# D*x written by VectorE into the y bank instead of transposed in by TensorE, and ScalarE's square of y behind the high half of mix

### What does this kernel compute?

```python
D_res = D[None, None, :, None] * padl(x)
xs = x * dt[..., None]
...
Y_diag = jnp.einsum('bhcij,bcjhd->bcihd', Gm * L, xs)
...
Y_off = jnp.einsum('bckhn,bchdn,bhck->bckhd', C, states, state_decay)
y = (Y_diag + Y_off).reshape(b, l + pad, NH, HD) + D_res
...
y = y * jax.nn.silu(gate)
yg = y.reshape(b, l, G, GROUP_SIZE)
var = jnp.mean(yg * yg, axis=-1, keepdims=True)
y = (yg * jax.lax.rsqrt(var + EPS)).reshape(b, l, DIN) * norm_w
return y @ out_proj_w.T
```

### What was edited?

D comes into SBUF as one value for each head, the same on all partitions (d_b), by way of a small tensor in DRAM. Right behind xs of a step VectorE multiplies the same transposed x by D and writes the product into ps_y, once y_sum of the step before has been taken out; the diagonal products then add to it. The dx tensor, GpSimd's products and TensorE's transposes of dx are gone. The y transposes, which overwrite ps_x, wait for that product instead of xs. ScalarE's square of y stands behind mix_hi instead of ahead of it. Semaphore declarations and counters are left out below.

```diff
@@ -91,6 +91,7 @@
 def layer_kernel(nc, x_in, w_xbc, w_dt, w_gate, w_out, w_base, w_routed, w_lora_b, params,
                  dt_bias, a_log, ident_in, tri_in, rows_rhs_in, rows_lhs_in, expert_ids, out):
     cum_dram = nc.dram_tensor("cum_rows", [HEADS, CUM_ROWS, SEQ], BF16, kind="Internal").ap()
+    d_dram = nc.dram_tensor("d_heads", [GROUPS, 2 * HT, P // HEAD_DIM], F32, kind="Internal").ap()
     with ExitStack() as ctx:
         def sb(name, shape, dt=F32):
             return ctx.enter_context(nc.sbuf_tensor(name, shape, dt))
...
@@ -360,6 +361,10 @@
         @block.sync
         def _(sp):
             sp.dma_start(part[:, :, :], x_in[0].rearrange("(c p) n -> p c n", p=P)).then_inc(x_loaded, 16)
+            with nc.allow_non_contiguous_dma("one D of each head"):
+                for q in range(P // HEAD_DIM):
+                    sp.dma_start(d_dram[:, :, q], params[1:GROUPS + 1, q * HEAD_DIM, PAR_D:PAR_D + 2 * HT]
+                                 ).then_inc(d_stored, 16)
             for dst, src in ((ident[:, :], ident_in), (tri[:, :], tri_in), (ids[:, :], expert_ids),
                              (lora_b[:, :, :], w_lora_b), (bias[:, :], dt_bias),
                              (alog_b[:, :], a_log.to_broadcast([P, HEADS])),
@@ -429,6 +434,9 @@
                     sp.dma_start(rows_lhs[rows, slot, :], mix_lo[0:P:2, 0, :]).then_inc(masks_in, 16)
 
             load_first(0)
+            sp.wait_ge(d_stored, 16 * 2)
+            sp.dma_start(d_b[:, :], d_dram.rearrange("g k q -> (g k q)").unsqueeze(0).to_broadcast([P, HEADS])
+                         ).then_inc(d_in, 16)
             for b in range(BATCH):
                 for i in range(2, len(FIRST_TILES)):
                     n = first_no(b, i)
@@ -608,7 +616,8 @@
                 pe.wait_ge(dt_a, b + 1)
                 a_all = y_off[:, :]
                 for c in range(CHUNKS):
-                    last = nc.tensor.matmul(ps_y[:, chunk(c)], a_all[:, chunk(c)], tri[:, :], start=True, stop=True)
+                    last = nc.tensor.matmul(ps_y[:, chunk(c)], a_all[:, chunk(c)], tri[:, :], start=(c == 0),
+                                            stop=(c == CHUNKS - 1), skip_group_check=True)
                 last.then_inc(cum_turned, 1)
                 nc.tensor.matmul(ps_x[:, :], tri[:, :], a_all, start=True, stop=True)
                 nc.tensor.matmul(ps_s[:, :], ones[:, :], a_all, start=True, stop=True).then_inc(cum_ready, 1)
@@ -648,20 +657,6 @@
                         nc.tensor.matmul(ps_s[:, :], c_keep[:, s % CHUNKS, :], state[:, :],
                                          start=True, stop=True).then_inc(yoff_ready, 1)
 
-                def open_sum(g, s):
-
-                    h, c = (s // CHUNKS) % 2, s % CHUNKS
-                    if s == CHUNKS:
-                        pe.wait_ge(dx_done, dx_no(b, g, HT))
-                    if s in (0, STEPS):
-                        pe.wait_ge(dx_done, dx_no(b, g, 2 * HT if s else 0))
-                    if not (isinstance(g, int) and g == 0 and s == 0):
-                        pe.wait_ge(ysum_done, gate_step(b, g, s - 1))
-                    for t in range(HT):
-                        nc.tensor.matmul(ps_y[:, chunk(t)], dx[:, h, t, chunk(c)], ident[:, :], is_transpose=True,
-                                         start=(t == 0), stop=False, skip_group_check=True)
-
-
                 pe.wait_ge(conv_done, first_no(b, HALF_0_TILES - 1) - b)
                 pe.wait_ge(cum_split, b + 1)
                 pe.wait_ge(cum_exps, 2 * b + 2)
@@ -670,7 +665,6 @@
                 open_step(0, 0)
                 for i in range(HALF_0_TILES, len(FIRST_TILES)):
                     first_tile(i)
-                open_sum(0, 0)
 
                 def body(g, last_group):
                     steps = LAST_TILE_STEPS if last_group else TILE_STEPS
@@ -689,6 +683,7 @@
 
                         pe.wait_ge(mix_lo_done, done(b, g, s))
                         pe.wait_ge(xs_lo_done, done(b, g, s))
+                        pe.wait_ge(seed_done, seed_no(b, g, s))
                         for j in range(HALF_HEADS):
                             cols = slice(j * HEAD_DIM, (j + 1) * HEAD_DIM)
                             for m, xx in ((mix_hi, xs_hi), (mix_hi, xs_lo), (mix_lo, xs_hi)):
@@ -721,14 +716,13 @@
 
                         pe.wait_ge(y_done, done(b, g, s))
                         if not is_last(last_group, s):
-                            pe.wait_ge(xs_done, done(b, g, s + 1))
+                            pe.wait_ge(seed_done, seed_no(b, g, s + 1))
                         for t in range(HT):
                             last = nc.tensor.transpose(ps_x[:, chunk(t)], y[:, chunk(t)], ident[:, :])
                         last.then_inc(y_turned, 1)
 
                         if not is_last(last_group, s):
                             carry(g, s + 1)
-                            open_sum(g, s + 1)
 
                         for i, tile in enumerate(steps[s]):
                             key = ("tile", s, i)
@@ -976,16 +970,14 @@
                         nc.scalar.activation(yt_hi[:, :, :].rearrange("p t i -> p (t i)"), ps_x[:, :],
                                              ACT.Copy).then_inc(yt_hi_done, 1)
 
+                        if c == CHUNKS - 2:
+                            hi_load(wg_hi, load_no(b, g, 2 * h + 1), range(1))
+                        if not is_last(last, s):
+                            hi_mix(g, s + 1)
                         act.wait_ge(y_done, done(b, g, s))
                         act.wait_ge(sq_done, done(b, g, s, 1))
                         nc.scalar.activation(y_sq[:, :], y[:, :], ACT.Square, scale=GROUP_CH ** -0.5,
                                              accum_out=ssq[:, s:s + 1]).then_inc(sq_done, 1)
-
-
-                        if c == CHUNKS - 2:
-                            hi_load(wg_hi, load_no(b, g, 2 * h + 1), range(1))
-                        if not is_last(last, s):
-                            hi_mix(g, s + 1)
                         if s >= CHUNKS and not last:
                             key = ("bg", s)
                             keep_bg(c, ring_no(b, g, key, last), ring_slot(b, key, last))
@@ -1052,13 +1044,6 @@
             pool.sem_inc(xs_lo_done, CREDIT)
             pool.sem_inc(y_done, CREDIT)
 
-            def make_dx(h, t, made, which):
-
-                pool.wait_ge(conv_done, made)
-                o = PAR_D + which * HT + t
-                nc.gpsimd.tensor_tensor(dx[:, h, t, :], x_cm[:, h, t, :], par[:, o:o + 1].to_broadcast([P, SEQ]),
-                                        ALU.mult).then_inc(dx_done, 1)
-
             nc.gpsimd.memset(minus_half[:, :], -0.5)
             nc.gpsimd.memset(ones[:, :], 1.0).then_inc(consts_done, 1)
             pool.wait_ge(consts_done, 1)
@@ -1089,26 +1074,6 @@
                 def lo_xs(g, s):
                     pool.wait_ge(xs_hi_done, done(b, g, s))
                     nc.gpsimd.tensor_tensor(xs_lo[:, :], xs[:, :], xs_hi[:, :], ALU.subtract).then_inc(xs_lo_done, 1)
-
-                pool.wait_ge(par_done, par_no(b, -1))
-                for t in range(HT):
-                    make_dx(0, t, first_no(b, FIRST_TILES.index(("x0", t))) - b, 2)
-
-                def ready_dx(g, s, last):
-
-                    if s == 0:
-                        return [(1, 0, first_no(b, HALF_0_TILES) - b if isinstance(g, int) and g == 0 else
-                                 tile_no(b, g - 1, 6, 0, False) - b, 1)]
-                    if s == 1:
-                        return [(1, 1, tile_no(b, g - 1, 7, 0, False) - b, 1),
-                                (1, 2, tile_no(b, g, 0, 0, last) - b, 1)]
-                    if s == 2:
-                        return [(1, 3, tile_no(b, g, 1, 0, last) - b, 1)]
-                    if last or s < CHUNKS:
-                        return []
-                    return {4: [(0, 0, tile_no(b, g, 3, 1, last) - b, 2)], 5: [(0, 1, tile_no(b, g, 4, 0, last) - b, 2)],
-                            6: [(0, 2, tile_no(b, g, 5, 0, last) - b, 2), (0, 3, tile_no(b, g, 5, 1, last) - b, 2)],
-                            7: []}[s]
 
                 pool.wait_ge(cum_exps, 2 * b + 2)
                 make_xd(0, 0)
@@ -1150,10 +1115,6 @@
                             nc.gpsimd.tensor_tensor(rstd[:, c:c + 1], var[:, c:c + 1], minus_half[:, :],
                                                     ALU.pow).then_inc(rstd_done, 1)
 
-                        if s == 0:
-                            pool.wait_ge(par_done, par_no(b, g))
-                        for h_dx, t, made, which in ready_dx(g, s, last):
-                            make_dx(h_dx, t, made, which)
                         if c == CHUNKS - 1 and next_tiles(s, last):
                             lo_tile(tile_no(b, g, s + 1, 0, last), tile_slot(b, s + 1, 0, last))
                         if c2 in (1, 2):
...
@@ -1346,6 +1306,13 @@
                     nc.vector.tensor_tensor(by_head(xs[:, :]), by_head(ps_x[:, :]),
```

(20 more changed lines are left out.)

### Where does the old version spend its time?

One profiled execution on the slowest core, in us unless ns is written; L12 is line 12 of the kernel. 1 busy time (PEld: TensorE's weight loads), 2 busy tenths in 40 slices (PEclk: granted clock), 3 DMA queues, 4 the chain that ended last, 5 costly groups with the idle time before them and its releaser, 6 DMA issues.

```text
span 1867.1 us, 33017 instructions
## 1 busy us (share of the span) xinstructions
PE 1754.8 (94%) x10664; PEld 1364.6 (73%) x10792; DVE 1338.5 (72%) x1945; ACT 1429.0 (77%) x2146; POOL 1108.0 (59%) x968
## 2 busy tenths in 40 slices
PE   5799999999999999998778999999999999999976
PEld 4577777777777777776556777777777777777754
DVE  6667677777777777776676776777777777777665
ACT  4788888888888888887147888888888888888851
POOL 3456666566666666664335666666656676666541
PEclk9999999999999999999789999999999999999987
DMA  4112221222212122111321221212122221212110
GB/s 141 62 53 75 69 68 46 80 66 77 69 46 82 67 68 74 48 51 47 96 89 47 69 76 51 74 69 74 43 78 69 74 69 46 95 54 68 47 57 23
DMA packets 48827, 124.15 MB, mean 66 GB/s; under 512 B 15136, under 2 KB 15648, under 8 KB 40336
## 3 DMA queue, kind: packets, MB, share of 16 engines
q1 hardware_dynamic: 48784, 123.60, 20.1%
HBM read 120.39 MB, written 2.88 MB: 66 GB/s over the span
## 4 chain that ended last, share of the span: by engine, by line
PE 44%; issue 15%; POOL 15%; DVE 11%; ACT 10%; DMA 3%; SPq 1%; POOLq 0%; ACTq 0%; DVEq 0%
PE ring L504 11%; PE ring L506 10%; PE ring L505 10%; POOL wg_lo L1049 4%; POOL tile_lo L1041 4%; DVE conv L1228 4%; DMA load_raw<-w_out 3%; PE ps_s L687 3%; PE ps_y L695 2%; PE ps_s L648 2%; POOL xs_lo L1091 2%; POOL dx L1059 2%; ACT L830 1%; ACT wo_hi L813 1%; PE ps_x L641 1%
## 5 line engine op out<-in xcount | busy, mean ns | idle before, releaser
L1228 DVE SCALAR_TENSOR_TENSOR conv<-ring,par,conv 128x511 f32<-128x511 f32 (+2 forms) x480 | 358.0, 747 | 49.5 <-ACT conv L820 37.3
L1041 POOL TENSOR_TENSOR tile_lo<-tile_raw,tile_hi 128x512 fp32r<-128x512 f32 x162 | 207.2, 1287 | 197.1 <-ACT tile_hi L793 197.1
L1129 POOL TENSOR_TENSOR y<-y_sum,gate 128x512 f32<-128x512 f32 x128 | 165.4, 1292 | 245.8 <-DVE y_sum L1383 219.1
L504 PE MATMUL ring<-xn_hi,tile_hi 128*128 128x512 f32 x648 | 269.5, 416 | 10.7 <-DVE conv L1228 5.0
L1410 DVE TENSOR_TENSOR yt_lo<-ps_x,yt_hi 128x512 fp32r<-128x512 f32 x128 | 88.5, 691 | 239.8 <-ACT yt_hi L976 239.8
L506 PE MATMUL ring<-xn_hi,tile_lo 128*128 128x512 f32 x648 | 256.9, 396 | 0.0
L505 PE MATMUL ring<-xn_lo,tile_hi 128*128 128x512 f32 x648 | 256.1, 395 | 0.0
L504 PE MATMUL ring<-wg_hi,xn_hi 128*128 128x512 f32 x536 | 220.4, 411 | 2.7 <-POOL wg_lo L1049 2.0
L504 PE MATMUL ring<-wo_hi,yt_hi 128*128 128x512 f32 x512 | 207.2, 405 | 13.3 <-DVE yt_lo L1410 13.3
L1359 DVE TENSOR_TENSOR mix_lo<-ps_diff,mix_hi 128x1024 bf16<-128x1024 f32 x128 | 156.5, 1223 | 84.5 <-ACT mix_hi L937 84.4
L1049 POOL TENSOR_TENSOR wg_lo<-load_raw,wg_hi 128x512 fp32r<-128x512 f32 x136 | 175.6, 1315 | 64.8 <-ACT wg_hi L801 62.6
(11 more groups left out here) (179 smaller groups left out, 4485.4 us busy)
## 6 DMA issues: line engine op xcount, KB each, us to landing
tile_raw<-w_xbc SPq DMA_DIRECT2D x160, 256.0 KB, 2.7
load_raw<-w_gate SPq DMA_DIRECT2D x32, 1024.0 KB, 4.9
load_raw<-w_out SPq DMA_DIRECT2D x32, 1024.0 KB, 4.9
part<-x_in SPq DMA_DIRECT2D x2, 1024.0 KB, 6.0
rows_rhs<-cum_rows SPq DMA_DIRECT2D x128, 6.0 KB
rows_lhs<-cum_rows SPq DMA_DIRECT2D x128, 6.0 KB
load_raw<-w_base SPq DMA_DIRECT2D x2, 1024.0 KB, 4.9
x_cm<-x_in SPq DMA_DIRECT2D x2, 1024.0 KB, 5.3
```

Of the source, the lines that this page charges most:

```text
L504: nc.tensor.matmul(dst, lh, rh, start=(k == 0), stop=False)
L1041: nc.gpsimd.tensor_tensor(tile_lo[:, slot, :], tile_raw[:, slot, :], f(tile_hi[:, slot, :]), ALU.subtract).then_inc(tile_lo_done, 1)
L1129: nc.gpsimd.tensor_tensor(y[:, :], y_sum[:, :], gate[:, s % 2, :], ALU.mult).then_inc(y_done, 1)
L1228: ins = nc.vector.scalar_tensor_tensor(out=total[:, d:SEQ], in0=ring[:, bank, 0:SEQ - d], scalar=par[:, o + 3 - d:o + 4 - d], in1=total[:, ...
```

### How fast was the old version?

| what | value |
|---|---|
| measured time | 1867.54 us, median of 3 |
| profiled execution, its own time | 1869.35 us |
| its span | 1867.1 us |
| mean granted TensorE clock | 0.978 of full speed |
| TensorE busy | 1754.8 us |
| ScalarE busy | 1429.0 us |
| VectorE busy | 1338.5 us |
| GpSimd busy | 1108.0 us |
| dx on GpSimd, one | 1040 ns |

### What was expected?

The prediction took TensorE, busy for 94% of the span, to bound the loop. From 46 us at most it kept 36 us: 1867.5 - 36 + 1 = 1832 us, 8 times in 10 between 1821 and 1849.

### Faster or slower?

New time over old: 0.9899, so faster.

The changed kernel takes 1851.24 us (median of 4 runs, 1849.36 to 1853.29) against 1869.74 us for the kernel before on the same chip: 0.9899 of it, 95% interval 0.9884 to 0.9915. That is 18.5 us faster, half of the 35.5 us that were forecast.

The account below looks back on a forecast made before the run.

Parts of the forecast that it names:

- four transposes a step: In TensorE's loop steps: removing the dx transposes saves 0.36 us a step, 46 us at most for 128 steps.
- The added product of VectorE: Right behind xs in each step: one product of 0.68 us, mostly taken out of VectorE's idle time.
- the last group, which have no projection: 12 steps of the last groups: y, yt_hi, yt_lo ends the step, so the removed 0.36 us becomes waiting.
- the steps in which TensorE is seen to wait for yt_lo: 15 steps where the removed 0.36 us becomes waiting; with the last groups excluded too, about 101 steps, 36 us, remain.
- The term for the opening: At the kernel's start: loading D and the two opening products may cost 1 us.
- The order of the square: ScalarE's square behind mix_hi: mix_lo starts some 0.8 us earlier, but by itself this gives almost nothing.

### Why was the prediction right in its direction and wrong in its size?

**What was right.** The change takes four transposes a step from TensorE, which hardly paused inside the steps, and that is where the time went: in steps 1, 2, 3, 5, 6 and 7 of the groups a step is 0.40 to 0.54 us shorter, 39.5 us in sum. The added product of VectorE, 0.69 us a step, was said to fall mostly into idle time; with the product narrowed to 165 ns the kernel took 1853.8 us, no less than the 1851.2 us of the changed kernel, so it costs nothing that shows. In steps 2, 3, 5 and 6 of the last group, which have no projection, nothing was gained, as forecast (9.55 against 9.53 us in step 2, 11.47 against 11.45 us in step 3).

**The main cause of the missing half: ScalarE's list.** The forecast counted the steps in which TensorE is seen to wait for yt_lo, 15, took the 0.36 us of those and of the last groups away, and let the others keep theirs. That step failed. (12 of the 15 waits lie in those same steps of the last groups, so these were also taken away twice; counted once, the saving would have been 113 steps and 41 us rather than 36 us, further from the truth.) A list that is not waited for yet may have next to no room. In step 0 of each group the output product had started 0.24 us behind the end of yt_lo before the change as well, with no wait listed; afterwards it waits 1.11 us. ScalarE works there without a pause for 18.5 us, from early in step 7 to yt_hi in step 0, with the roundings and scalings of the output weights in it, and the chain that ended last runs for 32 us, back to the start of step 6, through ScalarE's own earlier items and VectorE's, its convolution taps among them, and not through TensorE. So TensorE gave back in step 0 most of what it saved in steps 6, 7 and 0, whose sum only went from 36.97 to 36.68 us: step 0 alone went from 12.68 to 13.36 us, and step 4 from 12.80 to about 13.1 us. The waits for yt_lo grew from 13.3 us in 15 places to 40.8 us in 42.

With two roundings of ScalarE in these steps cut from 1.05 to 0.30 us each, the kernel took 1840.0 us and step 4 fell to 12.37 us; step 0 stayed at 13.49 us, because VectorE's half of the weights' low part then met GpSimd's and took 3.24 us instead of 1.23 us. With that half cut too, the kernel took 1823.0 us and step 0 fell to 12.54 us. Of the 28.3 us between the traced spans of the changed kernel and this last one 24.6 us lie in steps 0 and 4; 4.9 us are the opening's, where x landed earlier in that run. They were reached with work left out, so they show where the time is held and are no gain on offer.

In step 4 the list carries ScalarE's wait for the load of w_out: the step took 12.40 us plus that wait, for waits from 0.57 to 1.53 us. The wait is no new one, 0.75 to 1.11 us before in steps of 12.80 us; only there ScalarE's item ahead of it ended 5.35 us before step 4 began, and afterwards 4.48 us, so that the room of 0.09 to 0.45 us was gone.

**The term for the opening was mis-sized.** It was put at 1 us. The first diagonal product came at 81.2 us instead of 72.9 us, 8.4 us later, because the two gathers of D, 4 bytes an element, were issued right behind the load of x, which then landed at 13.45 us instead of 6.22 us. The size of this loss varies: in four other traces with the gathers in that place x landed at 9.72 to 12.61 us. With the gathers issued behind the first loads of weights x landed at 6.3 us and the first diagonal product came at 74.4 us. The total moved by only 2.3 us (1848.9 us), within the spread of the runs; in the traced execution the load of w_out came late in two steps and took back 3.7 us.

**The order of the square was judged right alone and wrong in the pair.** The forecast said that it gives almost nothing, since TensorE hardly waited for mix_lo. In the kernel before, the new order alone took 1868.7 us against 1868.4 us: nothing. But the changed kernel with the old order took 1868.2 us, so that most of the gain needs the new order too. In that kernel's trace the steps were still 12.1 us shorter than before, against 25.5 us with both parts, and 6.4 us were lost again in the opening. One item that moved with the order had been overlooked, the first rounding for wg_hi in steps 2 and 6: with the old order GpSimd's wg_lo ended 0.06 us ahead of TensorE's gate product in step 3 and held it, the next tile's low part behind it held the projection, and step 3 took 14.38 us instead of 13.93 us. Step 7 took 12.10 us instead of 11.81 us. A shorter list of TensorE meets the others' lists sooner; what had slack before had none afterwards. Steps 3 and 7 explain some 10 of the 17 us between the two medians; of the rest the profiled executions show little, and it stays open. Whether mix_hi or that rounding for wg_hi does more was not separated.

**The sum redone.** 39.5 us gained in six kinds of step, 13.8 us lost in steps 0 and 4, 8.4 us lost in the opening, 0.8 us gained between the sequences and 0.9 us lost at the end: 17.2 us, against 17.1 us between the spans and 18.5 us between the medians. The transposes themselves were slightly under-priced, 0.36 us for what measures 0.43 us a step.

### What carries over to other kernels?

"TensorE never waits here" is not "the others have room": for each kind of step, measure the distance from the end of each engine's last item to the TensorE item that needs it, add up the saving over all steps that the other engine's list runs through unbroken, and count only what is left. Two changes that each measure as nothing can be worth 1% together, so a part that shows no gain while another engine is in the way should be tried again with it removed. Look at the steps as well as at the total: here the product alone had shortened them by 12.1 us, and a slower opening hid half of that. Issue gathers of single elements behind the loads that the first work needs.

### What did the runs show of the hardware?

- VectorE and GpSimd stood in each other's way when both read two SBUF operands: VectorE's subtraction over 128x1024 took 3.24 us instead of 1.23 us, and its end, 1092.18 us, lies 1.09 us behind the end of GpSimd's item at 1091.09 us, as if it had only run then. GpSimd's next item, 1.05 us elsewhere, took 2.03 us. Narrowed to 128x128, VectorE's subtraction took 0.28 us in step 4, and 2.32 us in step 0, where GpSimd's item of 2.37 us had started 0.21 us ahead of it. The blocked item is recorded as busy and not as waiting. The Trainium skill, "SBUF — State Buffer", section "SBUF: two separate sides", says that the two engines' shared pair of ports is an exclusive lock held for a whole instruction, for a VectorE operation with two SBUF inputs against a GpSimd operation that reads SBUF; these rows agree.
- A gather of 4-byte elements, two issues, put 7.2 us on the landing of a 1 MB load issued just ahead of it (13.45 against 6.22 us), and in four other traces it landed at 9.72 to 12.61 us; with the gather behind the weights it landed at 6.34 us.
- Four transposes of 128x128 in fp32 cost TensorE 0.43 us when they stood behind four others; the distance from their own start to the next product had shown 0.36 us.
- VectorE's product from one PSUM bank to another took 691 ns for 512 columns and 165 ns for 8.
